# Local transformer: the second mixture ahead of the second gate and value pair, and the gates' activation table loaded ahead of the copies of the first mixture

### Which function is being tuned?

```
y = shift_half_the_channels_by_one_token(x)
q, k, v = y @ Wqkv                       # q, k normalised per head and rotated
p = softmax(q k' over this and the last window of 32 tokens)
x = x + (p v) @ Wo                       # here: sum over heads (p y) @ (Wv Wo)
z = layer_norm(shift(x)) * g + b
value, gate = z @ W1 + b1                # 341 hidden channels each
x = x + (value * gelu(gate)) @ W2 + b2
```

### What does the change do?

On TensorE, `mix(n - 3, 1)` moves from behind `hidden(..., 1)` to ahead of it. On ScalarE, `copy_mixed(n - 3, 1)` moves from behind the second `gelu` to ahead of it, and the load of the GELU table moves from the first `gelu` to behind the exponentials, ahead of `copy_mixed(n - 3, 0)`. The work is the same.

```diff
@@ TensorE
+                    if now(3):
+                        mix(n - 3, 1)
                     if group_at(n, 12) is not None:
                         hidden(group_at(n, 12), 1)
-                    if now(3):
-                        mix(n - 3, 1)
@@ ScalarE
                 def gelu(q, c):
                     n, k = INS[c], CH * q + c
-                    if c == 0:
-                        nc.scalar.preload_act_table_set("gelu_and_others")
...
                         exps(n - 2, 0)
                         exps(n - 2, 1)
+                    if group_at(n, 12) is not None:
+                        nc.scalar.preload_act_table_set("gelu_and_others")
...
                     if group_at(n, 12) is not None:
                         gelu(group_at(n, 12), 0)
-                        gelu(group_at(n, 12), 1)
                     if now(3):
                         copy_mixed(n - 3, 1)
+                    if group_at(n, 12) is not None:
+                        gelu(group_at(n, 12), 1)
```

### Where does the old version spend its time?

How to read it: one execution, slowest core, us unless ns; L and a number is a source line. 1 busy time by engine, 2 the same in 40 slices (tenths; PEclk the granted TensorE clock), 3 DMA queues, 4 the chain that set the end, 5 groups by cost and what they waited for, 6 DMA issues and landing times. The chain is left out here.

```text
span 5472.3 us, 143416 instructions
## 1 busy us (share of the span) xinstructions
PE 4684.0 (86%) x57103; PEld 3323.3 (61%) x57103; DVE 3691.4 (67%) x8589; ACT 2818.3 (52%) x6208; POOL 2814.0 (51%) x3349
## 2 busy tenths in 40 slices
PE   7699999999999999999999999965374999945896
PEld 3366666666666666666666666644263767623665
DVE  7777777777777777777777777747724656667443
ACT  2266666666666666666666565631022666641342
POOL 4476666767667667667776676711022333311000
PEclk9899999999999999999999999987587999967898
DMA  0211111111111111111111110000211000010102
GB/s 21 71 29 25 25 34 36 25 25 33 31 28 24 33 33 29 25 35 29 29 25 35 24 27 17 21 19 8 68 50 33 1 2 1 2 24 9 29 27 59
DMA packets 312164, 150.62 MB, mean 28 GB/s; under 512 B 146143, under 2 KB 301003, under 8 KB 311243
## 3 DMA queue, kind: packets, MB, share of 16 engines
q1 hardware_dynamic: 309451, 137.20, 10.4%
q0 software_dynamic: 2048, 4.20, 0.3%
HBM read 101.10 MB, written 27.41 MB: 23 GB/s over the span
## 5 line engine op out<-in xcount | busy, mean ns | idle before, releaser
L1435 POOL TENSOR_TENSOR loc_a<-loc_a,loc_b 128x512 f32<-128x512 f32 x768 | 979.0, 1278 | 236.5 <-DVE loc_b L1511 236.0
L1123 PE MATMUL psum<-loc_wqk,loc_xt 128*128 128x512 f32 x1536 | 824.8, 619 | 15.1 <-DVE loc_b L1511 5.9
L1186 PE MATMUL psum<-loc_m,xn_rows 128*128 128x128 f32 x6144 | 823.5, 277 | 5.2 <-DVE y_rows L1543 3.0
L1307 ACT ACTIVATE loc_sq<-psum 128x512 f32<-128x512 f32 x768 | 455.3, 593 | 684.0 <-PE psum L1123 683.5
L1460 POOL TENSOR_TENSOR loc_a<-loc_a,loc_rn 128x512 f32<-128x512 f32 x768 | 787.0, 1049 | 0.1
L1186 PEld LDWEIGHTS psum<-loc_m,xn_rows 128*128 128x128 f32 x6144 | 753.7, 193 | 48.3 <-issue 45.6
L1467 POOL TENSOR_TENSOR xn_cols<-xn_cols,loc_rec 128x512 f32<-128x512 f32 x384 | 394.0, 1047 | 686.0 <-DVE loc_rec L1538 685.6
L1507 DVE TENSOR_TENSOR loc_a<-psum,loc_rope 128x512 f32<-128x512 f32 x768 | 523.3, 681 | 330.3 <-ACT loc_sq L1307 318.6
L1344 ACT COPY xn_rows<-psum 128x512 f32<-128x512 f32 x768 | 411.9, 588 | 219.1 <-PE psum L1174 215.4
L1511 DVE TENSOR_TENSOR loc_b<-psum,loc_rope 128x512 f32<-128x512 f32 x768 | 520.6, 678 | 0.0
L1515 DVE TENSOR_REDUCE loc_n<-loc_sq 128x8 f32<-128x512 f32 x768 | 516.9, 673 | 0.0
(11 more groups left out here) (370 smaller groups left out, 8490.1 us busy)
## 6 DMA issues: line engine op xcount, KB each, us to landing
loc_x<-loc_shifted SPq DMA_DIRECT2D x192, 256.0 KB, 4.0
loc_shifted<-y_rows SPq DMA_DIRECT2D x144, 64.0 KB
loc_wqk<-in_L_ffn_Wqkv SPq DMA_DIRECT2D x24, 256.0 KB, 3.8
x_rows<-y_rows SPq DMA_DIRECT2D x96, 64.0 KB
x_rows<-y_rows SPq DMA_DIRECT2D x96, 63.5 KB
moe_w<-in_L_ffn_W SPq DMA_DIRECT2D x16, 256.0 KB, 4.7
l3a_qk<-l3a_rot SPq DMA_DIRECT2D x16, 256.0 KB, 2.1
grp_w<-in_L_ffn_W SPq DMA_DIRECT2D x16, 256.0 KB, 4.2
```

The lines of the kernel that those rows point to most:

```text
L1123: nc.tensor.matmul(ring("p", i, unit), xt[:, b % 2, t * P:(t + 1) * P], wqk[:, unit * 512:(unit + 1) * 512], start=True, stop=True).then_i ...
L1186: last = nc.tensor.matmul(y_bank[:, 0:P], u[:, i % 2, h // 2, h % 2, :], m[:, h, :], start=(h == 0), stop=(h == HEADS - 1))
L1307: nc.scalar.activation(sq[:, g % 2, :], ring("p", i, unit), ACT.Square).then_inc(sem["squared"], 1)
L1435: nc.gpsimd.tensor_tensor(part, part, b_[:, g % 2, :], ALU.add).then_inc(sem["added"], 1)
```

### How long did it take before?

| | before |
|---|---|
| median of 3 runs | 5482.02 us (5480.84 to 5488.46) |
| profiled execution, its span | 5474.09 us, 5472.3 us |
| granted TensorE clock, mean | 0.938 |
| busy PE, DVE, ACT, POOL | 86%, 67%, 52%, 51% |
| one GELU of 128x512 (L1375) | 0.69 us |
| one table load (L1371, L1378) | 1.28 us |
| one product on VectorE (L1576) | 0.75 us |
| two pieces' copies of one mixture (L1344 x2) | 1.07 us |

### What did the forecast say?

TensorE, doing the most work in the 48 turns with a gated feed-forward group, was taken as the bound. Filling its wait for the first GELU gives 48 x 0.33 = 16 us less: 5466 us, range 5452 to 5482.

### What happened to the run time?

The edit hardly moved the run time (-0.41%).

| | before | after |
|---|---|---|
| median of 20 runs | 5484.07 us (5471.74 to 5499.8) | 5461.76 us (5447.52 to 5474.37) |
| ratio | | 0.9959, 95% interval 0.995 to 0.9967 |
| profiled execution, its span | 5474.09 us, 5472.3 us | 5467.54 us, 5465.7 us |
| turn with a group, median in the trace | 20.30 us | 19.82 us |
| the turn behind it, difference turn by turn | | +0.06 us |

The kernel is 0.41% faster, 22 us, with an interval of 18 to 27 us. A turn is counted from the start of its first projection to the start of the next turn's.

What follows compares the result with a forecast made beforehand.

Steps and rivals of the forecast that it cites:

- The mixture fills the gap, its banks are free: TensorE, turns with a feed-forward group: the second mixture, 1.13 us, fills the 0.37 us wait for the first GELU, if banks are free.
- The table load gains nothing, as there is no wait to hide it in; the first GELU ends where it did: ScalarE, between exponentials and first mixture's copies: moving the 1.28 us load saves nothing; copies run later, the first GELU ends unchanged.
- the price of the load: ScalarE: the GELU table load was taken as 1.28 us, pushing the first mixture's copies to 2033.70 to 2034.77 us.
- 0.33 us in each of 48 groups, 16 us: TensorE, gated feed-forward groups: 0.33 us won in each of 48, 16 us in all, out of 48 x 0.36 = 17 us.
- Nothing in the next turn stands still on another clock: Turn after a group: its projection and VectorE's last product start about 0.3 us sooner, with nothing else seeming to hold it.
- The copies of the second mixture ahead of the second GELU could cost 34 us: ScalarE, strongest slower case: 1.07 us of copies delay the third gate, 0.7 us per group, 5516 us; slower by over 0.2%: 0.06.

### Why was the prediction right, and the steps in which it missed?

The prediction was 5466 us, 16 us less; measured were 5461.76 us, 22 us less. The main cause, outright: before, TensorE stood in every feed-forward turn until the first GELU had freed the bank for the second gate, 16.6 us in 45 turns by the idle time listed for those products. (The gated feed-forward takes gate and value products in three pairs, which share two banks of PSUM; a mixture is probabilities times inputs, in two pieces.) The second mixture, whose inputs were ready, now runs in that time. The idle time is gone, the turn fell from 20.30 to 19.82 us, and the kernel from 5484.07 to 5461.76 us. With the mixture moved and the table load left in its old place the turn was 19.83 us and the time 20 us under before; with the old order kept and the GELU and its load left out the turn was 19.64 us.

- "The mixture fills the gap, its banks are free." Held. The copies of the first mixture end 1.27 us later than before, still 0.35 us ahead of the second mixture's start (2031.53, 2031.88).
- "The table load gains nothing, as there is no wait to hide it in; the first GELU ends where it did." This step failed; it did not touch the time of the whole change. The copies start 0.04 us behind the exponentials (2032.42, 2032.46), which was read as no wait. But they were held by the first mixture on TensorE: in all 45 groups they start 0.42 us behind the start of its last product, and in 15 of them ScalarE stood idle 0.26 to 0.33 us for it. Put ahead of the copies, the load runs in that wait, and the first GELU starts 0.16 us sooner in the median (14.53 instead of 14.69 us into the turn). With the load moved alone, TensorE's stretch from the fourth part of the output projection to the next projection was 11.3 us shorter over the 45 groups, and the time 12 us (7 to 18) less. With the mixture moved as well, TensorE no longer waits for that GELU, and the load's place changed the turn by 0.01 us or less.
- On the price of the load: it took 1283 ns each of the 48 times in the trace before. It starts 0.02 us behind the exponentials (2029.15, 2029.17), the copies start 0.01 us behind it (2029.17 + 1.28, 2030.46), and in the old order the GELU 0.02 us (2034.83, 2034.85). The Trainium skill's "ScalarE: Activation LUTs", section "What ACT_TABLE_LOAD costs", gives 1283 ns for a load and adds 1380 ns of draining to each switch to another set of tables. On the load these traces agree; the draining does not stand on either side of it here, and the measurement decides.
- "0.33 us in each of 48 groups, 16 us." This term was mis-sized. The turn lost 0.47 to 0.48 us, the following one took 0.06 us more, so 0.41 us for each group; and 45 groups waited so, not 48: the last three come when no tile is projected any more, and TensorE waits there before and after the change. That gives 45 x 0.41 = 18.5 us, at the lower edge of the timed 18 to 27 us; where the rest of the median's 22 us lies, if it is more than scatter, is not shown.
- Why 0.48 and not 0.33: the gap was read from a row's end, 2035.22 us, that is, start and length of the fourth part of the output projection. What follows that part without a wait starts 0.98 us behind its start, not 1.05 us. By starts the wait was 2035.59 - 2034.17 - 0.98 = 0.44 us; the second pair itself, from its start to the next product's, went from 1.94 to 1.90 us. The prediction likewise added lengths for the mixture and the two pairs, 1.13 + 2.0 + 1.95 = 5.08 us, where by starts they take 2036.71 - 2031.88 = 4.83 us. The Trainium skill's "Perfetto Trace Analysis", section "Tensor Engine Instruction (MATMUL, LD_WEIGHTS)", says that the end of a TensorE row is an estimate, by the size of the instruction and a delay for SBUF, while its start is recorded; this trace agrees, with rows that begin before the one ahead of them has ended (2031.88 against 2030.90 + 1.05).
- "Nothing in the next turn stands still on another clock." Nearly. VectorE's third product starts 0.12 us behind the next projection before, and 0.19 us behind it after (2036.90 against 2036.71): VectorE gained 0.07 us less than TensorE. The next turn was 0.06 us longer in the three kernels with the mixture moved (distance 0.19) and 0.01 us shorter in the two without (0.12 in both). That VectorE sets the next turn's start is argued from this agreement; no run took it apart.
- "The copies of the second mixture ahead of the second GELU could cost 34 us." They cost nothing that the turns show: the turn was 19.82 us with the copies ahead of the GELU and 19.83 us with them left behind it, and the GELU started 1.16 us behind its pair in both.
- The table ahead of the prediction calls 1.07 us the copies of a mixture's two pieces; it is the two copies of one piece, as the prediction used it.

### What carries over to other kernels?

When an engine stands for a short time in front of one product because a bank is not yet read, and a later piece of its program already has its inputs, put that piece in front; check only that its own buffers are free by then and that the engine behind it still meets its next date. Size such a gap from starts to starts, in a place where the same pair of instructions follows without a wait, not from modelled ends. Once the wait is filled, making its cause end sooner is worth nothing more: the two halves of this change were worth 20 and 12 us each alone and 22 us together.

An instruction that follows the one before it without idle time may still be held by another engine. Measure its start against the start of what it reads, over many turns: a distance that never changes (0.42 us in 45 groups here) shows who sets it. Work that needs nothing from that engine, such as a table load, then belongs ahead of it.

### What did the runs show of the hardware that was not expected?

Twenty runs of one kernel lay 28 us apart, more than the whole gain. The traces show one source of it: here and there TensorE stands still within a series of small products that depend on nothing new, at other places in each execution. In the changed kernel, TensorE's rows of one turn:

```profile
1792.11 0.99 PE L1150 MATMUL psum<-loc_kt,loc_qt 64*32 64x64 f32 x78
...
1795.24 0.74 PE L1150 MATMUL psum<-loc_kt,loc_qt 64*32 64x64 f32 x50 [2.14 <-issue]
...
1797.71 1.06 PE L1159 MATMUL psum<-ident,xn_cols 128*128 128x128 f32 x4
```

The same turn of the kernel before:

```profile
1795.01 1.46 PE L1150 MATMUL psum<-loc_kt,loc_qt 64*32 64x64 f32 x128
...
1797.36 0.60 PE L1159 MATMUL psum<-ident,xn_cols 128*128 128x128 f32 x4
```

Busy time by engine in stretches of the changed kernel, with the granted clock behind POOL, then DMA share and GB/s:

```profile
1792.80:1795.50 2.70, 0.56 (x60) 0.40 (x44) 1.16 (x2) 0.00 (x0) 2.70 (x3) 1.00 0.02 6
1795.50:1799.50 4.00, 4.00 (x57) 2.77 (x35) 3.40 (x6) 1.29 (x3) 1.46 (x2) 0.57 0.01 4
```

The stand of 2.14 us splits the 128 products into 78 and 50. "issue" says that no semaphore that the profile shows ended it. Right behind it the granted clock fell from 2.4 GHz to 1.2 GHz for most of the next stretch (mean 0.57), and four transposes took 1.06 us instead of 0.60. This turn took 19.10 us (1784.76 to 1803.86) against 15.37 us (1787.66 to 1803.03) in the other trace, 3.7 us, nine times what a group gains from the change. So two single traces can't be compared by their spans: 6.6 us between these two, where the medians of 20 runs gave 22 us.

The DMA queues tell more. The only transfer that began in the changed kernel from 1792.8 to 1795.5 us is one packet of a queue of instructions, at the start of that stretch:

```profile
q8 instruction: 1, 0.02, 2.2%
```

It began at 1792.83 us and had landed at 1793.79; TensorE went on at 1795.24. Ahead of these small products TensorE stood 51 times for more than 0.5 us in this trace, 78 us in all. Each time a packet of this queue, 16 KB each, had begun 2.2 to 2.9 us before TensorE went on and had landed 1.2 to 1.6 us before it. The other five traces show the same at 49 to 55 stands each, 74 to 87 us in all, with 2.2 to 3.1 us from the packet's start and 1.1 to 1.6 us from its landing. The loop has 344 such packets in 3320 us, one in some 10 us, too few to lie there each time by chance. So the stands go with the fetching of instructions; why only some of the packets stop TensorE, and how much of the 28 us this makes, no run here shows.

The Trainium skill's "Runtime: NRT & Kernel Launch", section "Instruction fetch mechanics", says that instructions are streamed in blocks of 16 KiB by a DMA queue of the engine's own, and that crossing into the next block is mostly hidden. The size of the packets agrees; at these stands it was not hidden.
